# One-hot rows by one two-source comparison for ten tiles in a graph network on one Trainium2 core

## The chip, the cores and the metric

The kernel runs on one NeuronCore of a Trainium2 chip. The metric is device microseconds for one execution of the whole program. The engines are called as the profile calls them: PE (matmuls) with PEld (its weight loads), DVE (the vector engine), ACT (activations and copies), POOL (here it issues gathers, and later small vector work) and SP (it issues the plain transfers). Each has its own instruction stream; they meet through semaphores only.

## The reference

There are 6250 nodes with 64 features and 206250 edges (`src`, `dst`), sorted by `dst`. Four graph layers follow one another, each with a residual and a layer norm:

```python
x = _layernorm(x + L0(x, ps_w, edge_attr, cj, ci, src, dst))   # messages weighted by sigmoid(edge_attr @ ps_w)
x = _layernorm(x + L1(x, edge_index, ...))                     # two mean aggregations with 64x64 products and a relu
x = _layernorm(x + L2(x, edge_index, ...))                     # means over in-edges and over out-edges
x = _layernorm(x + L3(x, W1, b1, W2, b2, eps, src, dst))       # sum over in-edges, then 64 -> 256 -> 64
# an aggregation: jax.ops.segment_sum(x[src], dst, num_segments=N), divided by the count where it is a mean
```

## The kernel before

The nodes are cut into NB = 50 blocks of BN = 125. The kernel has a prologue, a **build** and five **passes** (p = 0 to 4).

The build runs once over the 50 blocks, two to a loop turn (`build_turn`, b = 0 and 1). It does two things for each block j.

First, it computes a slice of the 6250 x 6250 matrix of edge counts, which the five passes then use as stationary weights, so that an aggregation becomes dense matmuls. The edges of a block come in WB = 25 windows of 5 nodes with room for 256 edges, that is two tiles (WT = 2) of 128 edges. For each tile DVE makes two one-hot matrices in bf16 with an edge to a partition: KOH, 128 x 250 (KW = 250: which block the source is in, and which of the five nodes is the destination), and LOH, 128 x 128 (the place of the source in its block). PE multiplies LOH and KOH of a window's two tiles (L1098), ACT copies the sums out as fp8 (L999), and SP stores them; PE also transposes them by products with an identity (L1118), ACT copies those out (L1009) and SP stores the transposed matrix too. An edge's two keys stand in the columns KEYT and LOT; before each block ACT copies the 25 x 2 columns of its window to `keyc` and `loc` (`windows`, L976 and L977, f32, two buffers by b).

Second, it aggregates the messages of the first layer for block j without the matrix: POOL gathers the rows of 34 x 128 edges from `y_dram` into G, 34 indirect transfers (`rows_turn`, L719) with 128 row indices each from `srcc`; DVE multiplies the edge features by the weight vector (L476) and adds them up (L477), ACT takes the sigmoid (L989), DVE makes weighted one-hot matrices OHW (L501), and PE multiplies them with G (L1107). Layer norm of the sums follows a block later on DVE (`rows_stats`, `rows_done`) with the square root on ACT (`deviation`, L981).

**Order on DVE in a block:** dlc (L475), the product ea (L476), the reduce (L477), a wait for `cols`, then five groups g of OG = 5 windows, each with ten KOH and ten LOH operations (L488, L489) and one increment of `oh_ready`; `rows_done(j - 2)` stands behind group 1 and begins with a wait for ACT's square root (L434); then a wait for the sigmoid and the 34 OHW (L501), with `rows_stats(j - 1)` behind their second group. KOH and LOH are rings of 5 groups; DVE waits for `win_ready` (PE has used the slot) before it writes a group again.

**Order on POOL:** the 34 gathers of a block back to back, after a wait for `srcc` (loaded by SP) and for `ow_used` (PE has finished the block before last in that buffer of G). G has two buffers. POOL does nothing else in the build.

**Order on PE in a block:** the 50 count products (L1098), a wait for the block's gathers, then groups of seven L1107 with transposes (L1118) between them.

The prologue (up to about 115 us) computes the keys on DVE with whole-tile f32 operations (L387 to L398), while POOL is already gathering for the first blocks.

Of the kernel before, what the change touches and what calls it, by code (L numbers as in the profile page):

```python
# [7 lines left out]
F32 = mybir.dt.float32  # L8
BF16 = mybir.dt.bfloat16
# [3 lines left out]
ALU = mybir.AluOpType  # L13
ACT = mybir.ActivationFunctionType
AX = mybir.AxisListType.X

P = 128
# [4 lines left out]
WB = BN // WN  # L22
WGRP = -(-NB * WB // P)
WT = 2
WE = WT * P
KW = NB * WN
# [17 lines left out]
RING = 5  # L44
OG = 5
LG = 7
OR = 5


# [30 lines left out]
def build(nc, x_t, cj_t, ci_t, src, dst, samples, edge_attr, ps_w, w1, b1, w2, b2, w3, w3o, b3s, b3i, b3o,  # L80
# [13 lines left out]
    with ExitStack() as ctx:  # L94
        def sb(name, shape, dt, c=ctx):
            return c.enter_context(nc.sbuf_tensor(name, shape, dt))

        def sem(name):
            return ctx.enter_context(nc.semaphore(name))


        iota_key = sb("iota_key", [P, KW], BF16)
# [37 lines left out]
        with ExitStack() as lay0:  # L140
            OHW = sb("OHW", [P, OR * LG, BN], F32, lay0)
        XH = sb("XH", [P, NB, HW], BF16)
        RC = sb("RC", [BN, NB], F32)

        KEYT = sb("KEYT", [P, WT, WGRP * P], F32)
        LOT = sb("LOT", [P, WT, WGRP * P], F32)

        keyc = sb("keyc", [P, 2, WT, WB], F32)
        loc = sb("loc", [P, 2, WT, WB], F32)
        srcc = sb("srcc", [P, 2, BT], I32)  # L150
        dstc = sb("dstc", [P, 2, BT], I32)
        dlc = sb("dlc", [P, 2, BT], F32)
# [21 lines left out]
        with ExitStack() as lay0:  # L174
            KOH = sb("KOH", [P, OR * WT * OG, KW], BF16, lay0)
            LOH = sb("LOH", [P, OR * WT * OG, P], BF16, lay0)

# [74 lines left out]
        cols = sem("cols")  # L252
# [32 lines left out]
        NBAT = len(batches)  # L285
        GR, LR = WB // OG, -(-BT // LG)
        BANKS = ((0, 1), (2, 3), (4,))
# [26 lines left out]
        def need(e, s, v):  # L314

            if not isinstance(v, int) or v > 0:
                e.wait_ge(s, v)
# [4 lines left out]
        def _(e):  # L322
            st = Count(dve_step)

            def step(ins, wait=True):
                v = st(ins)
                if wait:
                    e.wait_ge(dve_step, v)
                return v
# [128 lines left out]
            def rows_stats(j, b):  # L458

                e.wait_ge(ow_used, LR * (j + 1))  # L460
                mark(taken, e.scalar_tensor_tensor(Z[:, 0, :], PS[0:BN, 5 + b, 0:D], ci[:, bass.ds(j, 1)], at(XS, j),
                                                   ALU.mult, ALU.add))
                statistics()

            def rows_done(j):
                normed(at(XS, j))
                split(at(XS, j), j)

            def build_turn(i, first=False):
                for b in range(2):  # L470
                    j = 2 * i + b

                    e.wait_ge(ed_in[b], 32 * (i + 1))
                    need(e, ow_ready, LR * (j - 1))
                    step(e.tensor_scalar(dlc[:, b, :], dstc[:, b, :], base[:, bass.ds(j, 1)], None, ALU.subtract), False)  # L475
                    step(e.tensor_tensor(ea[:, b, :, :], ea[:, b, :, :], psw[:, :].unsqueeze(1).to_broadcast([P, BT, D]), ALU.mult))  # L476
                    dotr(e.tensor_reduce(pac[:, b, :], ea[:, b, :, :], AX, ALU.add))  # L477

                    e.wait_ge(cols, COLS * (j + 1))
                    for g in range(GR):  # L480
                        n = b * GR + g

                        need(e, win_ready, NBK * (2 * GR * i + n - OR + 1))
                        for w in range(OG):
                            for h in range(WT):
                                t = (n % OR * OG + w) * WT + h
                                W = g * OG + w
                                e.tensor_scalar(KOH[:, t, :], iota_key[:, :], keyc[:, b, h, W:W + 1], None, ALU.is_equal)  # L488
                                ins = e.tensor_scalar(LOH[:, t, :], iota_key[:, 0:P], loc[:, b, h, W:W + 1], None, ALU.is_equal)  # L489
                        ohr(ins)  # L490
                        if g == 1 and not first:
                            rows_done(j - 2)

                    e.wait_ge(sig_ready, j + 1)
                    for g in range(LR):
                        n = b * LR + g

                        need(e, ow_used, 2 * LR * i + n - OR + 1)
                        for q in range(min(LG, BT - g * LG)):
                            t = g * LG + q  # L500
                            ins = e.tensor_scalar(OHW[:, (n % OR) * LG + q, :], iota_f[:, 0:BN], dlc[:, b, t:t + 1],  # L501
                                                  pac[:, b, t:t + 1], ALU.is_equal, ALU.mult)
                        owr(ins)
                        if g == 1 and not (first and b == 0):
                            rows_stats(j - 1, 1 - b)

            build_turn.grow = (2 * 7, 2, 2, 0, 0, 0, 0, 0, 2, 2 * GR, 2 * LR, 2)
            build_turn(0, True)
            loop(NB // 2 - 1, lambda i: build_turn(i + 1), build_turn.grow)
            rows_done(NB - 2)  # L510
            rows_stats(NB - 1, 1)
# [450 lines left out]
        def _(e):  # L962

            for n, (a, h, items) in enumerate(batches):
                e.wait_ge(col_ready, n + 1)
                to = (KEYT, LOT)[a][:, h, items[0] * P:(items[-1] + 1) * P]
# [4 lines left out]
            def windows(j, b):  # L971


                need(e, oh_ready, GR * (j - 1))
                window = bass.ds(j * WB, WB)
                e.activation(keyc[:, b, :, :], KEYT[:, :, window], ACT.Copy).then_inc(cols, 1)  # L976
                e.activation(loc[:, b, :, :], LOT[:, :, window], ACT.Copy).then_inc(cols, 1)  # L977

            def deviation(j):
                e.wait_ge(mv_ready, j + 1)  # L980
# [2 lines left out]
            def build_turn(i, first=False):  # L983
                for b in range(2):
                    j = 2 * i + b
                    windows(j + 1, 1 - b)

                    e.wait_ge(dot_ready, j + 1)
# [33 lines left out]
                    e.activation(over[:, bass.ds(j * CHK, CHK)], overc[:, b, :], ACT.Copy).then_inc(over_kept, 1)  # L1022

            windows(0, 0)
            build_turn(0, True)
            with e.Fori(0, NB // 2 - 1) as i:
# [40 lines left out]
        def _(e):  # L1067
# [17 lines left out]
            def build_turn(i):  # L1085
                for b in range(2):
# [16 lines left out]
                    for g in range(LR):  # L1103
                        e.wait_ge(ow_ready, LR * j + g + 1)
                        for q in range(min(LG, BT - g * LG)):
                            t = g * LG + q
# [32 lines left out]
            def parts(p):  # L1139
# [34 lines left out]
                def output(g, u):  # L1174
# [9 lines left out]
                    else:  # L1184
                        e.wait_ge(ts_ready, TS0[p] + ts * (j + 1))
                        W = (W1, W2, None, W3)[p]
                        ins = e.matmul(o, TS[:, 0, 0:BN], W[:, :], start=True, stop=p != 3)  # L1187
                        if p == 3:
# [158 lines left out]
```

## Time and profile before

| | us |
|---|---|
| median of three runs | 3351.54 (3345.55 to 3352.79) |
| span of the profiled execution | 3349.9 |
| prologue, up to the first KOH | about 119 |
| build, to the first product of the passes | to about 2362 |
| POOL's 1700 gathers, first start to last end | 72.4 to 2321.8 |
| passes | about 2362 to 3350 |

Busy shares of the span: PE 72%, PEld 65%, DVE 63%, ACT 42%, POOL 57%. A busy share is a mean over stages with different limits, so the build is read by itself. In a row of the groups by line stand the line, the engine, the operation, the tiles written and read with their shapes, the count, then busy time and mean time of one, then the engine's idle time just before them and what ended it.

### The profile page before, as it was taken

Reading aid. Unit: us, or ns where it says so; the run is one execution under the profiler, and the core shown is the slowest. Engines: PE = TensorE matmul, PEld = TensorE weight load, DVE = VectorE, ACT = ScalarE, POOL = GpSimd, SP = SyncE. Lnnn points to the kernel's source line nnn. Section 1 sums busy time; section 2 is a strip of 40 time slices with the busy share of each in tenths; the row PEclk is TensorE's granted clock in tenths of the full one; section 3 lists DMA queues with packets and bytes.
Section 4 is the critical chain, followed back from the end, with each engine's and each line's share of the span. In section 5 each row is a group of like instructions: output and inputs, shape, how many; then the busy total and the mean of one; then the engine's idle time right before and its main releaser. Section 6 shows DMA issues by size and latency. Waiting matters only on the chain.

```text
span 3349.9 us, 73283 instructions
## 1 busy us (share of the span) xinstructions
PE 2426.6 (72%) x22135; PEld 2182.1 (65%) x22135; DVE 2117.7 (63%) x8990; ACT 1390.2 (42%) x2763; POOL 1924.7 (57%) x2254
## 2 busy tenths in 40 slices
PE   0566666676666666766666667666799999999898
PEld 0455555565555555655555556555799999999897
DVE  3987778777777787777777777775443442144343
ACT  0455555565555555655555556555000110011222
POOL 5777777777777777777777777775132120022100
PEclk9655556655565555555555555556899999999998
DMA  5122333232223333322233332222775557877463
GB/s 124 51 86 81 92 91 92 91 90 83 78 82 92 91 92 91 92 82 79 81 91 92 91 91 90 84 77 76 245 251 185 184 175 263 273 214 212 170 204 108
DMA packets 199200, 411.72 MB, mean 123 GB/s; under 512 B 61465, under 2 KB 125529, under 8 KB 192473
## 3 DMA queue, kind: packets, MB, share of 16 engines
q1 hardware_dynamic: 141974, 349.92, 30.3%
q0 software_dynamic: 57152, 60.81, 9.7%
q8 instruction: 47, 0.77, 0.1%
q14 instruction: 27, 0.22, 0.0%
HBM read 325.41 MB, written 85.13 MB: 123 GB/s over the span
## 4 chain that ended last, share of the span: by engine, by line
PE 43%; POOL 33%; issue 13%; DMA 4%; ACT 2%; DVE 2%; SPq 2%; POOLq 0%; ACTq 0%; DVEq 0%
POOL G L719 32%; PE PS L1219 19%; PE PS L1107 11%; PE PS L1216 4%; PE PS L1118 3%; ACT pairs L1009 2%; DMA G<-y_dram,srcc 1%; SPq L848 1%; DMA srcc<-src_p 1%; PE PS L1171 1%; PE PS L1187 1%; PE PS L1098 1%; DMA pairs<-at_dram 1%; POOL EW L719 1%; PE PS L1160 1%
## 5 line engine op out<-in xcount | busy, mean ns | idle before, releaser
L719 POOL DMA_INDIRECT G<-y_dram,srcc x1700 | 1731.6, 1019 | 518.1 <-issue 516.6
L1107 PE MATMUL PS<-G,OHW 128*125 128x64 f32 x3400 | 767.2, 416 | 546.7 <-issue 282.0
L1107 PEld LDWEIGHTS PS<-G,OHW 128*125 128x125 f32 x3400 | 741.9, 331 | 559.7 <-issue 288.0
L488 DVE TENSOR_SCALAR KOH<-iota_key,keyc 128x250 bf16<-128x250 bf16 x2500 | 748.9, 305 | 0.0
L1009 ACT ACTIVATE pairs<-PS 125x512 fp8e4<-125x512 f32 (+1 forms) x650 | 348.9, 576 | 911.9 <-PE PS L1118 904.4
L489 DVE TENSOR_SCALAR LOH<-iota_key,loc 128x128 bf16<-128x128 bf16 x2500 | 668.8, 269 | 0.0
L1098 PE MATMUL PS<-KOH,LOH 128*128 128x250 bf16 x2500 | 460.1, 357 | 150.2 <-ACT pairs L999 121.8
L501 DVE TENSOR_SCALAR OHW<-iota_f,dlc,pac 128x125 f32<-128x125 f32 x1700 | 445.2, 362 | 91.3 <-ACT pac L989 91.3
L1098 PEld LDWEIGHTS PS<-KOH,LOH 128*128 128x128 bf16 x2500 | 288.3, 126 | 317.5 <-ACT pairs L999 192.7
L1219 PE MATMUL PS<-XN,pairs 128*128 128x128 f16 (+1 forms) x7500 | 464.1, 221 | 27.4 <-SPq L955 12.7
L1219 PEld LDWEIGHTS PS<-XN,pairs 128*128 128x128 fp8e4 x7500 | 447.6, 98 | 34.9 <-issue 17.6
L999 ACT ACTIVATE pairs<-PS 128x500 fp8e4<-128x500 f32 x750 | 400.0, 608 | 48.4 <-PE PS L1098 39.3
L1118 PE MATMUL PS<-ident_b,pairs 128*128 128x128 bf16 x2500 | 341.9, 310 | 65.7 <-ACT pairs L1009 65.7
L1118 PEld LDWEIGHTS PS<-ident_b,pairs 128*128 128x128 fp8e4 x2500 | 291.4, 155 | 101.2 <-issue 101.2
L1019 ACT ACTIVATE pairs<-pairs,most 128x1280 fp8e4<-128x1280 fp8e4 x250 | 338.2, 1353 | 0.0
L1050 ACT ACTIVATE TS<-PS 128x125 f32<-128x125 f32 (+1 forms) x200 | 55.1, 275 | 668.8 <-PE PS L1162 315.3
L797 POOL CAST XN<-XS x100 | 23.8, 238 | 453.2 <-DVE XS L663 453.2
L434 DVE RECIPROCAL lnrs<-lnsd 125x1 f32<-125x1 f32 x50 | 8.2, 163 | 416.8 <-ACT lnsd L981 416.8
L1219 PE MATMUL PS<-XH,pairs 128*128 128x192 bf16 x2500 | 216.3, 247 | 3.7 <-POOL XH L801 2.7
L1219 PEld LDWEIGHTS PS<-XH,pairs 128*128 128x128 fp8e4 x2500 | 209.5, 98 | 4.6 <-POOL XH L801 2.8
L1216 PE MATMUL PS<-XN,pairs 128*128 128x129 f16 x2500 | 156.2, 221 | 2.2 <-issue 2.0
L1216 PEld LDWEIGHTS PS<-XN,pairs 128*128 128x128 fp8e4 x2500 | 147.0, 98 | 5.1 <-issue 2.6
(158 smaller groups left out, 1711.5 us busy)
## 6 DMA issues: line engine op xcount, KB each, us to landing
pairs<-at_dram SPq DMA_DIRECT2D x200, 800.0 KB, 4.4
ea<-edge_attr SPq DMA_DIRECT2D x51, 1088.0 KB
at_dram<-pairs SPq DMA_DIRECT2D x50, 800.0 KB, 3.4
a_dram<-pairs SPq DMA_DIRECT2D x50, 800.0 KB, 3.6
pairs<-a_dram SPq DMA_DIRECT2D x50, 800.0 KB, 4.6
G<-y_dram,srcc POOLq DMA_INDIRECT x1700
XS<-x_t SPq DMA_DIRECT2D x1, 1562.5 KB
y_dram<-ytile SPq DMA_DIRECT2D x1, 1562.5 KB
```

Of the source, the lines that this page charges most:

```text
L488: e.tensor_scalar(KOH[:, t, :], iota_key[:, :], keyc[:, b, h, W:W + 1], None, ALU.is_equal)
L489: ins = e.tensor_scalar(LOH[:, t, :], iota_key[:, 0:P], loc[:, b, h, W:W + 1], None, ALU.is_equal)
L501: ins = e.tensor_scalar(OHW[:, (n % OR) * LG + q, :], iota_f[:, 0:BN], dlc[:, b, t:t + 1], pac[:, b, t:t + 1], ALU.is_equal, ALU.mult)
L719: e.indirect_dma_start(out=to, out_offset=None, in_=table, in_offset=bass.IndirectOffsetOnAxis(ap=index, axis=axis)).then_inc(s, 16)
L999: e.activation(slot[:, w:w + len(ws), :, :], PS[:, k, 0:len(ws) * KW].rearrange("p (w h l) -> p w h l", h=NB, l=WN), ACT.Copy, saturate=Fa ...
L1009: e.activation(slot[:, h0:h1, :], bank[:, 0:h1 - h0, :], ACT.Copy, saturate=False).then_inc(tr_out, 1)
L1019: e.activation(junk[:, k * cw:(k + 1) * cw], slots[:, b, k * cw:(k + 1) * cw], ACT.Relu, bias=most[:, 0:1], saturate=False, accum_out=over ...
L1098: ins = e.matmul(PS[:, k, q * KW:(q + 1) * KW], LOH[:, t, :], KOH[:, t, :], start=h == 0, stop=h == WT - 1)
L1107: ins = e.matmul(PS[0:BN, 5 + b, 0:D], OHW[:, ((b * LR + g) % OR) * LG + q, :], G[:, b, t, :], start=t == 0, stop=t == BT - 1)
L1118: ins = e.matmul(bank[:, k * PITCH:(k + 1) * PITCH], slots[:, b, h * PITCH:(h + 1) * PITCH], ident_b[:, :], start=True, stop=True)
L1216: m = e.matmul(sums[:, q, 0:wide], slots[:, u, n * PITCH:(n + 1) * PITCH], x3[:, u * (NB // RING) + k, 0:wide], start=u == 0 and k == 0 an ...
L1219: m = e.matmul(sums[:, u, 0:wide], slots[:, u, n * PITCH:(n + 1) * PITCH], x3[:, n, 0:wide], start=n == 0, stop=n == NB - 1)
```

## The change

The one-hot tiles of a group (ten tiles) are no longer made by twenty tensor_scalar operations with a per-partition scalar, but by two tensor_tensor operations: one compares the numbers 0 to 249, repeated for ten tiles, with the ten keys, each repeated along its tile, and writes the ten KOH tiles; the other does so for LOH with 0 to 127. For that the keys of a block are kept in bf16 and twice each, side by side, in the order of the tiles, so that each operand is read in pairs of adjacent bf16 values. ACT's copies write them in that form.

```diff
@@
 LG = 7
+TG = OG * WT
 OR = 5
@@
-        keyc = sb("keyc", [P, 2, WT, WB], F32)
-        loc = sb("loc", [P, 2, WT, WB], F32)
+        keyc = sb("keyc", [P, 2, WB * WT, 2], BF16)
+        loc = sb("loc", [P, 2, WB * WT, 2], BF16)
@@
                         need(e, win_ready, NBK * (2 * GR * i + n - OR + 1))
-                        for w in range(OG):
-                            for h in range(WT):
-                                t = (n % OR * OG + w) * WT + h
-                                W = g * OG + w
-                                e.tensor_scalar(KOH[:, t, :], iota_key[:, :], keyc[:, b, h, W:W + 1], None, ALU.is_equal)
-                                ins = e.tensor_scalar(LOH[:, t, :], iota_key[:, 0:P], loc[:, b, h, W:W + 1], None, ALU.is_equal)
+                        at0, w0 = n % OR * TG, g * TG
+                        for to, col, cols_of in ((KOH, keyc, KW), (LOH, loc, P)):
+                            full = [P, TG, cols_of // 2, 2]
+                            twos = iota_key[:, 0:cols_of].rearrange("p (c s) -> p c s", s=2).unsqueeze(1).to_broadcast(full)
+                            want = col[:, b, w0:w0 + TG, :].unsqueeze(2).to_broadcast(full)
+                            ins = e.tensor_tensor(to[:, at0:at0 + TG, :].rearrange("p t (c s) -> p t c s", s=2), twos, want, ALU.is_equal)
                         ohr(ins)
@@
-                e.activation(keyc[:, b, :, :], KEYT[:, :, window], ACT.Copy).then_inc(cols, 1)
-                e.activation(loc[:, b, :, :], LOT[:, :, window], ACT.Copy).then_inc(cols, 1)
+                for to, frm in ((keyc, KEYT), (loc, LOT)):
+                    twice = frm[:, :, window].rearrange("p h w -> p w h").unsqueeze(3).to_broadcast([P, WB, WT, 2])
+                    e.activation(to[:, b, :, :].rearrange("p (w h) c -> p w h c", h=WT), twice, ACT.Copy).then_inc(cols, 1)
```

## Rows read from the trace of the kernel before

**Rows 1.** The page: POOL in 40 equal slices of the span; the chain by engine.
```profile
POOL 5777777777777777777777777775132120022100
...
PE 43%; POOL 33%; issue 13%; DMA 4%; ACT 2%; DVE 2%; SPq 2%; POOLq 0%; ACTq 0%; DVEq 0%
```
**Rows 2.** Groups by line, 1000 to 1450 us: the gathers and two of ACT's copies.
```profile
L719 POOL DMA_INDIRECT G<-y_dram,srcc x343 | 345.7, 1008 | 104.5 <-issue 104.2 <-DMA srcc<-src_p 0.3
...
L999 ACT ACTIVATE pairs<-PS 128x500 fp8e4<-128x500 f32 x150 | 79.9, 609 | 7.9 <-PE PS L1098 6.4
...
L976 ACT ACTIVATE keyc<-KEYT 128x50 f32 x10 | 2.4, 245 | 1.6 <-DVE LOH L489 1.6
```
**Rows 3.** Timeline of POOL: start us, duration us, engine, line, operation; mid-build, and the end.
```profile
1197.78 0.95 POOL L719 DMA_INDIRECT G<-y_dram,srcc  x1 [0.30 <-issue]
1199.03 2.12 POOL L719 DMA_INDIRECT G<-y_dram,srcc  x1 [0.30 <-issue]
1201.46 0.94 POOL L719 DMA_INDIRECT G<-y_dram,srcc  x1 [0.30 <-issue]
1202.71 0.95 POOL L719 DMA_INDIRECT G<-y_dram,srcc  x1 [0.30 <-issue]
...
2320.87 0.94 POOL L719 DMA_INDIRECT G<-y_dram,srcc  x1 [0.30 <-issue]
```
**Rows 4.** Waits of DVE, 1000 to 1450 us: total us, times, longest us.
```profile
DVE lnrs L434 <- ACT lnsd L981: 82.7, 10, 8.9
DVE OHW L501 <- ACT pac L989: 18.8, 10, 2.2
```
**Rows 5.** Timeline of DVE beside the gathers of rows 3.
```profile
1197.93 2.41 DVE L476 TENSOR_TENSOR ea<-ea,psw 128x2176 f32<-128x2176 f32 x1
1200.38 2.42 DVE L477 TENSOR_REDUCE pac<-ea 128x34 f32<-128x2176 f32 x1
```
**Rows 6.** Timeline of DVE and POOL in the last block of the build.
```profile
2271.74 2.42 DVE L476 TENSOR_TENSOR ea<-ea,psw 128x2176 f32<-128x2176 f32 x1
...
2272.80 2.18 POOL L719 DMA_INDIRECT G<-y_dram,srcc  x1 [0.30 <-issue]
```
**Rows 7.** Timeline of DVE and POOL in the prologue, 87 to 102 us.
```profile
89.73 1.49 DVE L394 TENSOR_SCALAR EW<-T 128x2560 f32<-128x2560 f32 x1
91.14 1.50 DVE L395 TENSOR_SCALAR EW<-T 128x2560 f32<-128x2560 f32 x1
...
95.53 2.83 DVE L397 TENSOR_TENSOR T<-T,EW 128x2560 f32<-128x2560 f32 x1
98.39 2.82 DVE L398 TENSOR_TENSOR T<-T,EW 128x2560 f32<-128x2560 f32 x1
...
87.26 4.08 POOL L719 DMA_INDIRECT G<-y_dram,srcc  x1 [0.30 <-issue]
...
96.62 2.55 POOL L719 DMA_INDIRECT G<-y_dram,srcc  x1 [0.30 <-issue]
```
**Rows 8.** Timeline of POOL while DVE makes KOH and LOH tiles.
```profile
1181.16 0.97 POOL L719 DMA_INDIRECT G<-y_dram,srcc  x1 [0.30 <-issue]
...
1182.44 1.01 POOL L719 DMA_INDIRECT G<-y_dram,srcc  x1 [0.30 <-issue]
```
**Rows 9.** Timeline of DVE and PE: OHW, two groups of one-hot tiles, and the last KOH.
```profile
1192.71 5.15 DVE L501 TENSOR_SCALAR OHW<-iota_f,dlc,pac 128x125 f32<-128x125 f32 x20
...
1202.71 0.28 DVE L488 TENSOR_SCALAR KOH<-iota_key,keyc 128x250 bf16<-128x250 bf16 x1
...
1206.50 3.20 PE L1107 MATMUL PS<-G,OHW 128*125 128x64 f32 x14 [10.31 <-DMA G<-y_dram,srcc]
...
1207.98 0.24 DVE L489 TENSOR_SCALAR LOH<-iota_key,loc 128x128 bf16<-128x128 bf16 x1
...
1209.77 0.26 DVE L489 TENSOR_SCALAR LOH<-iota_key,loc 128x128 bf16<-128x128 bf16 x1
...
2303.73 0.45 DVE L488 TENSOR_SCALAR KOH<-iota_key,keyc 128x250 bf16<-128x250 bf16 x1
```

## The prediction, made before the change was run

> **What bounds the kernel now.** I read the page first. In its slices [rows 1] POOL is busy at seven tenths from the fourth slice to the 28th and then drops; those slices are the build of the count matrix, and the one-hot rows that the change touches are made only there. The chain that ended last runs through POOL for 33% of the span and through "issue" for 13%. So the question is not how busy DVE is but what POOL does in the build. The groups by line of a stretch in its middle answer that [rows 2]: 343 gathers (L719) are busy 345.7 us and idle 104.5 us, 104.2 of it "issue", together 450 us of 450. POOL waits for nobody; it issues gathers end to end. The reader should see that idle time put down to "issue" is a fixed 0.30 us behind every gather [rows 3], so it belongs to the price of a gather: 0.945 + 0.305 = 1.25 us. A block of 125 nodes takes 34 of them, 42.5 us; the measured cost is 450.2 / 343 x 34 = 44.6 us. The excess of 2.1 us a block is where DVE comes in.
>
> DVE, in the same stretch, waits 82.7 us for the deviation of the layer norm (L434 behind ACT's L981) and 18.8 us for the sigmoid (L501) in ten blocks [rows 4], some 10 us a block. Those two events follow the landing of POOL's gathers, by PE's matmuls and ACT's copies. DVE time that is taken out of the one-hot rows therefore goes into these waits first, and moves the end by nothing.
>
> **How DVE reaches POOL.** The excess shows in single gathers. Of the gathers in [rows 3], the one at 1199.03 takes 2.12 us where its neighbours take 0.94 to 0.95. It starts inside the tensor_tensor of L476 (1197.93, 2.41 us [rows 5]), which ends at 1200.34; the gather ends at 1201.15, 0.81 us later. The gather at 1197.78, begun 0.15 us ahead of that operation, takes 0.95. The next operation, the reduce of L477, as long but with one input (1200.38 to 1202.80), lets the gather at 1201.46 go by in 0.94. At the other end of the build it is the same [rows 6]: the gather at 2272.80 ends at 2274.98, 0.82 us behind the end of L476 at 2274.16. I read this rule: some 0.13 us after its start (0.945 less 0.815) a gather needs something that a DVE operation with two SBUF inputs holds for its whole length; if it meets one it ends 0.82 us after that operation. Each of the two is 1.2 us over, more than half of a block's excess, and there is one L476 a block.
>
> What happens between two such operations in a row is seen before the build [rows 7]. L397 and L398 are tensor_tensor operations 30 ns apart; the gather at 96.62 ends at 99.18, 0.82 us behind the end of L397 (98.36), although L398 is then running. So a waiting gather gets through at the seam, and the rest of it runs beside the next operation. The gather at 87.26 ends at 91.34, 0.12 us after L394, although L395 had started at 91.14 without a wait: seams without a semaphore let POOL through too.
>
> The comparisons that go away hardly hold it. While KOH and LOH tiles are made one by one, gathers take 0.97 to 1.02 us [rows 8], some 0.03 us above the free 0.945; about 15 gathers fall in the 18.3 us of a block (below), 0.4 us a block.
>
> The Trainium skill speaks to both points (SBUF — State Buffer, Who interferes with whom). It says that a Vector operation with two SBUF inputs contends with a GpSimd instruction that reads SBUF, and infers that tensor_tensor does not stall a gather's descriptor generation, since that needs the write side; the same section has tensor_scalar in its two-port modes lock GpSimd out. By that inference the change would take a lock away. The gather of 2.12 us speaks against the inference; it is the second rival below.
>
> **The change part by part.** *Removed:* per block 50 + 50 tensor_scalar operations (L488, L489). 20 such pairs run from 1202.71 to 1210.03 [rows 9], 0.366 us a pair, so 18.3 us a block of DVE, and 0.4 us of POOL.
>
> *Added:* per block five tensor_tensor of 2500 bf16 elements a partition (KOH) and five of 1280 (LOH), both inputs in SBUF. No bf16 one of that kind is in the trace. Bounds: f32 ones take 2.41 us for 2176 elements [rows 5] and 2.83 us for 2560 [rows 7], 1.10 ns an element; that is the upper end, 2.76 and 1.41 us. With one source, f32 takes 1.49 us for 2560 (L394 [rows 7]), 0.58 ns an element, and bf16 takes 0.28 us at 250 and 0.24 us at 128 [rows 9], 0.3 ns an element: halving the element's size halved the time. Two sources cost twice one source (1.10 against 0.58), so two bf16 sources should cost 0.55 ns an element: K = 1.38 us for KOH, L = 0.71 us for LOH, 2.09 us a pair. I take this end, since the keys stored twice let every operand be read in runs of two adjacent bf16. Less than 0.55 is excluded by the factor of two between one and two sources. DVE falls from 18.3 to 10.5 us a block; the 7.8 us go into the two waits named above. The Trainium skill gives 1224 ns for a bf16 tensor_tensor of 2048 elements (VectorE: DVE Perf Modes, the tier table); the estimate from it, with its fixed part of some 150 cycles, is 1.46 and 0.82 us, and the sum below would then come to 3589 us.
>
> *What the new operations cost POOL.* They come as K L K L, then after the layer norm of the block before (L492) K L K L K L. A gather released at the end of a K goes on beside the L, and the next gather asks 1.25 us later: 0.54 us into the next K, which ends 2.09 us after the last one. It waits 0.84 us. A gather released at the end of an L asks 1.25 us later, 0.13 us before K ends, and is then in the same step. So POOL locks to one gather per pair, 2.09 us in place of 1.25: five pairs lose 4.2 us a block. If the phases were random instead, the mean wait would be (K² + L²) / 2(K + L) = 0.58 us at each of 10.45 / 1.83 = 5.7 gathers, 3.3 us; with 0.1 to 0.15 us more for each operation's fixed part, 5.2 to 5.7 us.
>
> *Moved or changed beside that:* ACT's two copies (L976, L977) write 100 elements for 50. From 245 ns at 50 to 609 ns at 500 [rows 2] an element is 0.8 ns, so 0.04 us more each, 0.08 us a block; it lies before the sigmoid, for which DVE waits anyway, and OHW is ready at 1197.8, 8.7 us before the matmuls that read it (1206.5) [rows 9]. Without that cover it would be 4 us in all. The semaphores (cols, oh_ready, win_ready) count as before; oh_ready now comes behind an operation of the same kind, and no wait is added. PE's and SP's work is the same.
>
> *The sum:* 4.2 - 0.4 = 3.8 us a block, 50 blocks, since POOL has gathers to issue until 2321.8 [rows 3], later than the last block's one-hot rows (2303.7, the last KOH [rows 9]): +190 us. What follows the last gather, and the five passes, have neither gathers nor the new operations. 3349.9 + 190 = 3540 us of span; the median of the runs lies 1.6 us above the profiled span: **3542 us**.
>
> **The rivals.** *Pairs are not read as pairs* (the repeated operands have a step of 0 around each pair). K = 2.76, L = 1.41. After the end of a K a gather asks at 1.25, waits 0.16 to the end of L, and asks again 1.25 us on, 1.51 us before the end of the next K: 1.67 us a pair, 8.35 a block, less 0.4, x 50 = +397: 3749 us. For it: no such operand is in the trace. Against: the factor of two of every other bf16 row.
> *Gathers are not held* by these operations (faster). Place: the first 0.13 us of a gather that meets a KOH tensor_tensor. It decides if such gathers stay at 0.95 us; then the trains cost POOL nothing and the present 0.4 us a block falls away: -20 us, 3331 us. More cannot come, as DVE's saving lies in its waits. This is what the inference of the Trainium skill in that section would give. For it only that the held gathers were seen beside f32; against it all of [rows 3, 6, 7].
> *The seams do not open:* DVE runs K L K L without a semaphore wait, where L398 had one on L397, and holds POOL from the first to the last. A train of length T costs T - 0.62 on average: 3.6 + 5.7 = 9.3 us, less 0.4, x 50 = +445: 3796 us. Against it L394 and L395, and the short holds during the one-by-one comparisons, which also run without waits.
>
> **How the numbers follow.** Forecast (locked or random phases, 3.3 to 5.7 us: 3497 to 3617) 0.73; unpaired 0.12; not held 0.07; seams closed 0.05; some mixture that ends near zero 0.03. A measurement of this kernel tells about 0.2% (7 us) from no change. Faster 0.07, same 0.03, slower 0.90. The range must reach to the unpaired case to leave out no more than 0.2: 3480 to 3770.
>
> **What would show it.** Gathers that start inside KOH's or LOH's operation and end 0.82 us behind its end; per block 34 gathers in some 48 us; L719's mean from 1008 ns [rows 2] to about 1120 in mid-build, its 0.30 us of issue unchanged; KOH at 1.4 and LOH at 0.7 us; DVE's waits for lnsd and the sigmoid longer by 7 us and more a block. Gathers at 0.95 inside those operations would prove the core wrong; KOH at 2.7 us its size.

## The result and the profile after

The changed kernel takes 3495.94 us (3494.01 to 3498.77) against 3352.06 us: a ratio of 1.0437, 95% interval 1.0422 to 1.0452. It is 144 us slower. The prediction was 3542 us, slower, with a range of 3480 to 3770 us. The profiled execution has a span of 3492.7 us, 142.8 us more than before.

The page of the changed kernel first: POOL in 40 slices of the span, the chain by engine, and the group of the gathers (now L720).

```profile
POOL 5877777777777777777777777777232111012100
...
POOL 53%; PE 28%; issue 16%; DMA 1%; DVE 1%; ACT 0%; POOLq 0%; SPq 0%; DVEq 0%; ACTq 0%
...
L720 POOL DMA_INDIRECT G<-y_dram,srcc x1700 | 1877.2, 1104 | 518.1 <-issue 518.1
```

Beside [rows 1] the chain is now POOL for more than half of the span. The page of the kernel before has 1731.6 us for the same 1700 gathers and the same 518.1 us of idle time behind them. The gathers alone became 145.6 us longer (1877.2 against 1731.6), which is the whole loss, and none of it is waiting for something that the profile names.

The groups by line from 1000 to 1450 us, as [rows 2]: gathers, the two new operations, one of ACT's copies.

```profile
L720 POOL DMA_INDIRECT G<-y_dram,srcc x322 | 351.8, 1093 | 98.1 <-issue 98.1
...
L490 DVE TENSOR_TENSOR KOH<-iota_key,keyc 128x2500 bf16<-128x2500 bf16 x48 | 70.1, 1461 | 0.0
...
L490 DVE TENSOR_TENSOR LOH<-iota_key,loc 128x1280 bf16<-128x1280 bf16 x48 | 39.1, 815 | 0.0
...
L979 ACT ACTIVATE keyc<-KEYT 128x100 bf16 x10 | 2.9, 287 | 1.6 <-issue 1.6
```

322 gathers fill 449.9 us, so a block of 34 takes 47.5 us where it took 44.6. The waits of DVE in that stretch, as [rows 4]:

```profile
DVE lnrs L435 <- ACT lnsd L983: 141.0, 10, 14.2
DVE OHW L502 <- ACT pac L991: 60.9, 9, 7.0
```

DVE waits 14.1 us a block for the deviation and 6.8 us for the sigmoid, where it was 8.3 and 1.9. Its comparisons did get cheaper, and all of that time turned into waiting.

The place where the time goes is the timeline of DVE and POOL. A train is here a run of groups whose KOH and LOH operations (K and L) follow one another without a wait; a block has a train of two groups behind the reduce and one of three behind the layer norm. A gather is said to be over by what it takes beyond the free 0.945 us. This is one train of three:

```profile
1246.95 1.46 DVE L490 TENSOR_TENSOR KOH<-iota_key,keyc 128x2500 bf16<-128x2500 bf16 x1
1248.33 0.82 DVE L490 TENSOR_TENSOR LOH<-iota_key,loc 128x1280 bf16<-128x1280 bf16 x1
1249.06 1.45 DVE L490 TENSOR_TENSOR KOH<-iota_key,keyc 128x2500 bf16<-128x2500 bf16 x1
1250.43 0.82 DVE L490 TENSOR_TENSOR LOH<-iota_key,loc 128x1280 bf16<-128x1280 bf16 x1
1251.17 1.45 DVE L490 TENSOR_TENSOR KOH<-iota_key,keyc 128x2500 bf16<-128x2500 bf16 x1
...
1246.67 0.95 POOL L720 DMA_INDIRECT G<-y_dram,srcc  x1 [0.31 <-issue]
1247.92 1.30 POOL L720 DMA_INDIRECT G<-y_dram,srcc  x1 [0.30 <-issue]
1249.53 1.80 POOL L720 DMA_INDIRECT G<-y_dram,srcc  x1 [0.30 <-issue]
1251.64 1.80 POOL L720 DMA_INDIRECT G<-y_dram,srcc  x1 [0.30 <-issue]
1253.74 0.94 POOL L720 DMA_INDIRECT G<-y_dram,srcc  x1 [0.30 <-issue]
```

The first KOH ends at 1248.41; the gather that began inside it, at 1247.92, ends at 1249.22, 0.81 us later. The second KOH ends at 1250.51, the gather of 1249.53 at 1251.33, 0.82 us later, and the third pair repeats it: the starts of the gathers at 1249.53 and 1251.64 stand 2.11 us apart, the period of K and L, in place of 1.25. The gathers get through at the seam although the next LOH has begun 0.08 us before its KOH ends. No semaphore links the two engines here; they meet in the hold alone. In the train of two, after the reduce:

```profile
1226.97 1.50 DVE L490 TENSOR_TENSOR KOH<-iota_key,keyc 128x2500 bf16<-128x2500 bf16 x1
...
1226.97 0.94 POOL L720 DMA_INDIRECT G<-y_dram,srcc  x1 [0.30 <-issue]
1228.22 1.06 POOL L720 DMA_INDIRECT G<-y_dram,srcc  x1 [0.30 <-issue]
1229.59 1.80 POOL L720 DMA_INDIRECT G<-y_dram,srcc  x1 [0.30 <-issue]
```

one gather is free, and the next two are 0.12 and 0.86 us over. A block's five long gathers lose 0.36 + 0.86 + 0.86 + 0.12 + 0.86 = 3.1 us. The whole timeline of the build agrees: 300 gathers are 0.13 us old while a KOH runs, 250 of them end 0.81 to 0.83 us behind its end, and the other 50 are those that start together with the KOH behind the reduce.

### The profile page after: what moved, and what is told of

It is laid out like the page before. It is cut to its first block, busy times and chain, and to the rows that moved or that the text cites. A ratio compares the mean times of both kernels' runs of the same rounds, so it can differ in the third digit from the quotient of the medians.

```text
span 3492.7 us, 68783 instructions
## 1 busy us (share of the span) xinstructions
PE 2419.8 (69%) x22135; PEld 2176.9 (62%) x22135; DVE 1730.1 (50%) x4490; ACT 1393.2 (40%) x2763; POOL 2069.6 (59%) x2254
## 4 chain that ended last, share of the span: by engine, by line
POOL 53%; PE 28%; issue 16%; DMA 1%; DVE 1%; ACT 0%; POOLq 0%; SPq 0%; DVEq 0%; ACTq 0%
POOL G L720 52%; PE PS L1221 18%; PE PS L1218 4%; PE PS L1173 1%; PE PS L1189 1%; PE PS L1109 1%; DMA pairs<-at_dram 1%; POOL EW L720 1%; PE PS L1162 1%; PE PS L1191 0%; PE PS L1184 0%; PE PS L1185 0%; PE PS L1120 0%; DMA bst_dram<-bstart 0%; PE PS L1100 0%
## 5 line engine op out<-in xcount | busy, mean ns | idle before, releaser
L720 POOL DMA_INDIRECT G<-y_dram,srcc x1700 | 1877.2, 1104 | 518.1 <-issue 518.1
L490 DVE TENSOR_TENSOR KOH<-iota_key,keyc 128x2500 bf16<-128x2500 bf16 x250 | 365.2, 1461 | 0.0
L490 DVE TENSOR_TENSOR LOH<-iota_key,loc 128x1280 bf16<-128x1280 bf16 x250 | 203.6, 814 | 0.0
```

Source lines behind the costliest of these rows:

```text
L490: ins = e.tensor_tensor(to[:, at0:at0 + TG, :].rearrange("p t (c s) -> p t c s", s=2), twos, want, ALU.is_equal)
L720: e.indirect_dma_start(out=to, out_offset=None, in_=table, in_offset=bass.IndirectOffsetOnAxis(ap=index, axis=axis)).then_inc(s, 16)
```

## The experiments

**Take away the second SBUF input, and with it the hold.** The theory is that a gather is held by a DVE operation with two SBUF inputs until that operation ends. One operand of the comparisons moves to PSUM:

```diff
-twos = iota_key[:, 0:cols_of].rearrange(...)
+twos = iota_p[:, 0:cols_of].rearrange(...)       # iota_p = PS[:, 7, 0:KW], f32, written once in the prologue
```

> The changed kernel, but the numbers 0 to 249 that the comparisons repeat are kept as f32 in PSUM (bank 7, free in the build), so each of the ten tensor_tensor operations of a block has one SBUF input in place of two; nothing else moves. Theory (a gather is held by an operation with two SBUF inputs, for as long as it runs): gathers that meet a KOH or LOH operation take 0.94 us, the 5 held gathers of a block are gone, and the time falls below the kernel before, by its 0.4 us a block: about 3331 us, although the operations may run at one element a clock (2.7 us and 1.4 us in place of 1.46 and 0.81). Rival (the loss comes from the length of the new operations or from later oh_ready, not from a held gather): the time stays at 3496 us or rises.

3325.61 us, ratio 0.9931 (0.9914 to 0.9948): 170 us under the changed kernel and 0.7% under the kernel before. The groups by line, 1000 to 1450 us:

```profile
L722 POOL DMA_INDIRECT G<-y_dram,srcc x348 | 346.8, 996 | 106.1 <-issue 105.5 <-DMA srcc<-src_p 0.6
L492 DVE TENSOR_TENSOR KOH<-PS,keyc 128x2500 bf16<-128x2500 f32 x50 | 137.7, 2754 | 0.0
...
L492 DVE TENSOR_TENSOR LOH<-PS,loc 128x1280 bf16<-128x1280 f32 x50 | 74.1, 1481 | 0.0
```

and the timeline of DVE and POOL at the start of a train of three:

```profile
1205.32 2.76 DVE L492 TENSOR_TENSOR KOH<-PS,keyc 128x2500 bf16<-128x2500 f32 x1
...
1206.31 0.94 POOL L722 DMA_INDIRECT G<-y_dram,srcc  x1 [0.30 <-issue]
```

The operations take nearly twice as long as in the changed kernel, a gather that starts inside one takes 0.94 us, and the kernel is faster than the changed one. So neither the length of the new operations nor a later oh_ready made the loss. The Trainium skill (SBUF — State Buffer, Who interferes with whom) has a Vector operation with at most one SBUF input, outside the two-port modes, not contend with GpSimd; the gather of 0.94 us agrees.

**The control: the same operations with that operand in SBUF.**

```diff
+iota_k32 = sb("iota_k32", [P, KW], F32)
-twos = iota_key[:, 0:cols_of].rearrange(...)
+twos = iota_k32[:, 0:cols_of].rearrange(...)
```

> The control for the run with the numbers in PSUM: the same numbers in f32, so that the comparisons run as long as there (2.75 and 1.48 us), but kept in SBUF, so each operation has two SBUF inputs. Only the memory of one operand differs between the two runs. Theory (a held gather waits for what is left of the operation): one gather per pair loses some 1.42 us and one 0.15, the first of the longer train 1.6, together 8.1 us a block, less the 0.4 that go away: 3352 + 50 x 7.7 = about 3737 us, close to the prediction's case of pairs that are not read as pairs (3749). Rival (PSUM made the run fast for another reason than the second SBUF input, such as the f32 operand): about 3326 us as there.

3732.78 us, ratio 1.1140 (1.1122 to 1.1159). Groups by line, 1000 to 1450 us:

```profile
L722 POOL DMA_INDIRECT G<-y_dram,srcc x292 | 361.8, 1239 | 89.0 <-issue 89.0
...
L492 DVE TENSOR_TENSOR KOH<-iota_k,keyc 128x2500 bf16<-128x2500 f32 x44 | 121.5, 2762 | 0.0
L492 DVE TENSOR_TENSOR LOH<-iota_k,loc 128x1280 bf16<-128x1280 f32 x44 | 65.1, 1481 | 0.0
```

and the timeline of DVE and POOL in a train of three, of DVE the first KOH:

```profile
1047.20 2.76 DVE L492 TENSOR_TENSOR KOH<-iota_k,keyc 128x2500 bf16<-128x2500 f32 x1
...
1048.10 2.68 POOL L722 DMA_INDIRECT G<-y_dram,srcc  x1 [0.30 <-issue]
1051.08 1.10 POOL L722 DMA_INDIRECT G<-y_dram,srcc  x1 [0.30 <-issue]
1052.49 2.37 POOL L722 DMA_INDIRECT G<-y_dram,srcc  x1 [0.30 <-issue]
1055.16 1.10 POOL L722 DMA_INDIRECT G<-y_dram,srcc  x1 [0.30 <-issue]
1056.56 2.37 POOL L722 DMA_INDIRECT G<-y_dram,srcc  x1 [0.30 <-issue]
```

The operations are as long as with PSUM (2762 and 1481 ns against 2754 and 1481) and the rest of the program is the same; the memory of one operand is worth 407 us. The gather of 1048.10 ends at 1050.78, 0.82 us behind that KOH (1049.96). The later gathers show the two steps of the prediction's unpaired rival: 1.42 us over at each KOH, 0.15 at each LOH. That rival's price, 3749 us, is within 0.5% of this run; the changed kernel itself runs at the paired rate.

**The same cure for the old hold.** The product ea held gathers before the change too [rows 3, 5]; here its weight vector psw moves to PSUM.

```diff
-step(e.tensor_tensor(ea[:, b, :, :], ea[:, b, :, :], psw[:, :].unsqueeze(1)..., ALU.mult))
+step(e.tensor_tensor(ea[:, b, :, :], ea[:, b, :, :], psw_p.unsqueeze(1)..., ALU.mult))   # psw_p = PS[:, 7, 256:256 + D]
```

In the kernel before:

> The kernel before with one edit: psw is read from PSUM in the product ea, so that L476 has one SBUF input. Theory: the one held gather a block (1.6 us over on average) takes 0.94 us: 3352 - 50 x 1.6 = about 3272 us. Rival (the long gather is long for another reason, such as the transfers that run at that time): 3352 us.

3269.17 us, ratio 0.9764 (0.9748 to 0.9780). Together with the comparisons' operand in PSUM:

> As the run with the numbers in PSUM, and also the weight vector psw of L477 (ea times psw) read from PSUM, so that no long DVE operation of the build has two SBUF inputs. Theory: the 1.6 us a block by which L476 holds a gather in the kernel before go too: 34 gathers in 42.7 us, 3352 - 50 x (1.6 + 0.4) = about 3250 us. If DVE becomes the bound with its slower comparisons, about 3330 us or more. Rival (no holding): 3496 us or more.

3250.09 us, ratio 0.9707 (0.9691 to 0.9724): the fastest version here, 2.9% under the kernel before and 246 us under the change. Groups by line, 1000 to 1450 us, of the old comparisons with psw in PSUM:

```profile
L721 POOL DMA_INDIRECT G<-y_dram,srcc x356 | 341.8, 960 | 108.5 <-issue 108.2 <-DMA srcc<-src_p 0.3
...
L478 DVE TENSOR_TENSOR ea<-ea,PS 128x2176 f32<-128x2176 f32 x10 | 24.0, 2395 | 0.0
```

and of the version with both operands in PSUM:

```profile
L724 POOL DMA_INDIRECT G<-y_dram,srcc x359 | 340.8, 949 | 109.4 <-issue 108.8 <-DMA srcc<-src_p 0.6
...
L494 DVE TENSOR_TENSOR KOH<-PS,keyc 128x2500 bf16<-128x2500 f32 x52 | 143.2, 2754 | 0.0
...
L481 DVE TENSOR_TENSOR ea<-ea,PS 128x2176 f32<-128x2176 f32 x11 | 26.5, 2412 | 0.0
```

The product is no shorter than in [rows 5] (2395 and 2412 ns), only its input has moved. The mean gather falls from 1008 ns [rows 2] to 960 and 949; the free one is 0.94 [rows 3]. With both operands moved a block takes (340.8 + 109.4) / 359 x 34 = 42.6 us, POOL's floor of 34 x 1.25 us within 0.2 us, and POOL is still the bound.

**Each part of the change alone.** ACT's copies, beside the old ones and read by nobody:

```diff
+for to, frm in ((keyd, KEYT), (lod, LOT)):        # bf16, [P, 2, WB * WT, 2]
+    twice = frm[:, :, window].rearrange("p h w -> p w h").unsqueeze(3).to_broadcast([P, WB, WT, 2])
+    e.activation(to[:, b, :, :]..., twice, ACT.Copy).then_inc(cols, 1)
```

> The kernel before, with ACT's two new copies (keys in bf16, twice each) made in addition to the old ones and read by nobody; the comparisons are the old ones. Theory: ACT's copies are covered, 3352 us. Rival (ACT's longer copies delay the sigmoid and with it the block): above 3352 us by up to 50 x 0.6 = 30 us.

3343.38 us, ratio 0.9985 (0.9976 to 0.9995). The copies cost nothing. The interval lies just under one, and the profiled executions show where: the gathers beside the product are 75.0 us over in the whole build, where the kernel before has 82.2. So on average they meet the product nearer to its end; what shifts them is not shown. And KOH alone as one operation for ten tiles, LOH as before:

```diff
 e.tensor_tensor(KOH[:, at0:at0 + TG, :]..., twos, want, ALU.is_equal)
+for w in range(OG):
+    for h in range(WT):
+        W = g * OG + w
+        ins = e.tensor_scalar(LOH[:, at0 + w * WT + h, :], iota_key[:, 0:P], locf[:, b, h, W:W + 1], None, ALU.is_equal)
```

> One part of the change alone: KOH tiles by one tensor_tensor of 2500 elements a group, LOH tiles by ten tensor_scalar operations as before. A gather asks 0.13 us after its start and is held to the end of the operation if it meets one. Theory: per block five KOH operations of 1.46 us, with some 1.6 us of short comparisons between them; a gather released at the end of a KOH asks again 1.25 us later, between KOH operations, and the next one meets the next KOH some 0.5 us before its end: about 1.4 us a block for KOH where the full change has 3.1, some 0.2 left from LOH, so 3352 + 50 x (1.4 + 0.2 - 0.4) = about 3415 us. If a gather's wait did not depend on phase, the loss would go with the held time, 5 x 1.37 of 10.5 us: 3352 + 0.65 x 144 = 3446 us.

3429.79 us, ratio 1.0234 (1.0216 to 1.0251). It lies halfway between the two expectations, which the time therefore does not separate; the timeline of POOL in a train of three does:

```profile
1125.13 1.28 POOL L723 DMA_INDIRECT G<-y_dram,srcc  x1 [0.30 <-issue]
1126.71 0.94 POOL L723 DMA_INDIRECT G<-y_dram,srcc  x1 [0.30 <-issue]
1127.96 1.49 POOL L723 DMA_INDIRECT G<-y_dram,srcc  x1 [0.30 <-issue]
1129.75 0.95 POOL L723 DMA_INDIRECT G<-y_dram,srcc  x1 [0.30 <-issue]
1131.01 1.48 POOL L723 DMA_INDIRECT G<-y_dram,srcc  x1 [0.30 <-issue]
```

Every second gather goes free between two KOH and the others are 0.34 and 0.55 us over, the pattern that the phases gave. So the waits go by phase. The sizes in that expectation were off: over the build the gathers inside KOH lose 116 us, 2.3 us a block where 1.4 was expected (a train of two loses 0.66 us, and in some blocks the first gather of the train of three loses 0.85 to 0.94), none is lost to LOH where 0.2 was expected, and the gathers beside the product lose 67 us in place of 82.

**Is it the length of the holding operations or the phase?** The same operations in the other order:

```diff
-for to, col, cols_of in ((KOH, keyc, KW), (LOH, loc, P)):
+for to, col, cols_of in ((LOH, loc, P), (KOH, keyc, KW)):
```

> The changed kernel with the two operations of a group in the other order, LOH before KOH; the same operations in the same number. Theory (phases are fixed, a gather's wait is what is left of the operation that it meets): inside a train the lock of one gather per pair stays (0.86 us lost), but the first gather of the train of three pairs asks about 0.33 us before the end of a KOH that now ends later, and loses some 1.07 us in place of 0.34, the first of the train of two loses 0.8 in place of 0.1: about 1 us a block more, 3496 + 48 = about 3545 us. Rival (only the total length of holding operations counts): 3496 us.

3557.35 us, ratio 1.0611 (1.0594 to 1.0629): 61 us over the changed kernel, with the same work. The timeline of DVE and POOL in a train of three:

```profile
1131.34 0.83 DVE L490 TENSOR_TENSOR LOH<-iota_key,loc 128x1280 bf16<-128x1280 bf16 x1
1132.08 1.45 DVE L490 TENSOR_TENSOR KOH<-iota_key,keyc 128x2500 bf16<-128x2500 bf16 x1
...
1132.34 2.01 POOL L720 DMA_INDIRECT G<-y_dram,srcc  x1 [0.30 <-issue]
1134.66 1.80 POOL L720 DMA_INDIRECT G<-y_dram,srcc  x1 [0.30 <-issue]
1136.77 1.80 POOL L720 DMA_INDIRECT G<-y_dram,srcc  x1 [0.30 <-issue]
```

The locked gathers are 1.80 us as before; the first one is 2.01 in place of 1.30, since the first KOH now ends 0.73 us later in the train. In the train of two the first long gather is 0.85 us over in place of 0.12. Only the entry into the trains changed. And each operation cut in two:

```diff
-full = [P, TG, cols_of // 2, 2]
+full = [P, OG, cols_of // 2, 2]
+for t0 in (0, OG):                                # five tiles each
```

> The changed kernel with each operation cut in two (five tiles each): 20 operations of about 0.75 and 0.4 us a block in place of 10. Theory: a gather waits only for what is left of a shorter operation; by the phases 1.5 us a block less than the full change: 3496 - 73 = about 3423 us, although DVE is busy a little longer. Rival (the total length of holding operations counts): 3496 us or a little more.

3442.58 us, ratio 1.0269 (1.0252 to 1.0287): 53 us less than the change with as many compared elements and twice the operations, where 73 us less was expected. Gathers in its train of three:

```profile
1125.44 1.34 POOL L721 DMA_INDIRECT G<-y_dram,srcc  x1 [0.30 <-issue]
1127.09 1.22 POOL L721 DMA_INDIRECT G<-y_dram,srcc  x1 [0.30 <-issue]
1128.61 1.22 POOL L721 DMA_INDIRECT G<-y_dram,srcc  x1 [0.30 <-issue]
1130.14 1.13 POOL L721 DMA_INDIRECT G<-y_dram,srcc  x1 [0.30 <-issue]
```

A gather is now 0.2 to 0.4 us over, what is left of a shorter operation; with LOH and KOH together it is 2.0 us a block in place of 3.1. The two runs show that the total length of the holding operations does not set the loss; what is left of the one that a gather meets does.

## Why the prediction was right, and which term was off

*POOL is the bound, DVE's saving is worth nothing:* right. DVE's two waits grew by 5.8 and 4.9 us a block, and the gathers' 145.6 us are the whole of the loss; what follows the last gather became 2.8 us shorter.

*A gather asks 0.13 us after its start and is held to the end of an operation with two SBUF inputs, then needs 0.82 us:* right, in bf16 as in f32. The pair of runs that differ in one operand's memory shows it: 3326 against 3733 us. With it falls the second rival. The Trainium skill (SBUF — State Buffer, Who interferes with whom) infers that tensor_tensor does not stall descriptor generation, as that needs the write interface. The gathers of 1.80 us are held by tensor_tensor all the same, and the measurement decides; which part of a gather waits, no run here shows.

*Seams open without a semaphore:* right, with an overlap of 0.08 us between the operations. The rival of closed seams fell.

*K + L = 2.09 us:* 2.11 from start to start, in part by luck. The rate held: (1461 - 815) / (2500 - 1280) = 0.53 ns an element for the forecast 0.55. But the operations last 1.46 and 0.81 us, not 1.38 and 0.71, as the sum had no fixed part, and each starts 0.08 us before the last one ends, which the sum did not have either; the two omissions nearly cancel. The Trainium skill's figure (VectorE: DVE Perf Modes, the tier table) gave an estimate of 1.46 and 0.82 us for single operations, and the rows have 1461 and 815 ns. Because of the 0.08 us of overlap the sum with those durations end to end (3589 us) was further off.

*Five pairs lose 4.2 us a block:* this is the term that was mis-sized; they lose 3.1. The lock costs 0.86 us a pair (predicted 0.84), but only from the second pair of a train on. I charged it to all five pairs; the first pair of each train costs what the phase at entry leaves, 0.36 us in the train of three and 0.12 in the train of two. 5 x 0.84 = 4.2 became 3 x 0.86 + 0.48 = 3.1. The 1.1 us a block between them are 55 us, while the sum was 47 us above the profiled span (+190 against +142.8). The timelines of the two profiled executions name the 8 us between these. The gathers beside the product lose 88.1 us where they lost 82.2, a term that the prediction left unchanged: 5.9 us. The old comparisons had cost 17.4 us, not 20: 2.6 us. The other gathers lose 2.3 us more, and the end after the last gather is 2.8 us shorter. That 3496 is also what the case of random phases gave (3497) is chance: the phases are fixed, as the swap of KOH and LOH shows. The timeline shows how regular they are: the train of two starts within 0.01 us of a gather's start in all 48 blocks that have one, and the train of three 0.24 to 0.36 us after one in 42 of 48. The reason is read from the order of the work and was not tested: the train of two stands behind the product (L477 in the changed kernel), whose end releases a gather, and the train of three behind ACT's deviation, which follows the landing of a block's last gather by way of PE's products.

*The old comparisons cost POOL 0.4 us a block:* right. With the product's hold gone from both, moving the comparisons' operand as well takes 3269.2 to 3250.1 us, 19 us or 0.38 us a block. In the profiled kernel before the gathers during KOH and LOH are 17.4 us over, 0.35 us a block. The 23 us between 3325.6 and 3348.2 also contain a shift in the gathers beside the product, which lose 72.1 us there in place of 82.2.

*ACT's copies:* 287 against 245 ns [rows 2], 0.04 us each as predicted, and covered.

## What to carry to other kernels

Where POOL issues indirect gathers back to back and is the bound, look through DVE's program for long operations with two SBUF inputs: each can hold a gather to its end, and a slower one with one input in PSUM cost nothing here (2.75 us against 1.46 us an operation, and 170 us less in all). Two inputs are not the only sign, though. Whole-tile f32 operations with one SBUF input held gathers in the prologue of the kernel before: L395, a tensor_scalar, ends at 92.64 [rows 7], and this gather asks inside it and ends 0.80 us later:

```profile
91.64 1.80 POOL L719 DMA_INDIRECT G<-y_dram,srcc  x1 [0.30 <-issue]
```

The reduce, with one input and 2.42 us long, let a gather go by [rows 3, 5]; what sets the two apart was not tested. What a holding operation costs is not its length but what is left of it when a gather asks, so order and cut matter and a busy share does not show it. And time saved on an engine that waits on the bound was worth nothing here, while what its operations did to the bound was worth 144 us.

## What the runs showed of the hardware that was not expected

A tensor_tensor with one f32 input in PSUM and one bf16 in SBUF was as fast as with both in SBUF: 2754 against 2762 ns for 2500 elements, 1481 for 1280 in both. An operation does not seem to hold from its start in the profile: the 50 gathers that began within 10 ns of a KOH behind the reduce (1226.97 above) took 0.94 us, though by the prediction's reading they ask 0.13 us later. That KOH had begun 0.08 us before the reduce ended; whether that is the reason was not tested.
